# Attention and gated experts: constant rows by VectorE, counts summed by a matmul, prologue fills over four banks, first stack loaded in halves

### What is the reference?

```python
def ffn(tokens):                       # 8 experts, top 2, N = 8192 tokens
    cap = int(1.25 * N / E)            # 1280
    probs = softmax(x @ gate_w.T)
    top2_w, top2_idx = top_k(probs, 2)
    counts = bincount(top2_idx.reshape(-1), length=E)
    keep = counts <= cap               # an expert over capacity is dropped whole
    ...
    out = contrib.reshape(N, 2, H).sum(axis=1)

def attn(x):
    q, k, v = heads(x @ Wq.T + bq), heads(x @ Wkv.T + bkv)
    dots = (q * hd ** -0.5) @ k.T
    attn = softmax(where(causal, -1e9, dots))
    return (attn @ v) @ Wo.T + bo

x = x + 0.5 * ffn(layernorm(x))
x = x + attn(layernorm(x))
x = x + 0.5 * ffn(layernorm(x))
```

### What does the change do?

- The constant rows of `k_stack` are copied by VectorE and no longer by ScalarE, ahead of the v fills in the plan.
- In the prologue the fills go in turn to `misc` and the three `st` banks; the fills of v 2 and 3 and of the first gate logits move in between the `s` units, and the projections of groups 1 to 3 start at units 8, 17, ... 53 (before: 2, 11, ... 47).
- The first group's stack is loaded in two halves of columns, each as soon as its half is stored; its first 16 `s` units wait for the first half alone.
- The counts are summed over partitions by a matmul with ones into `misc` and no longer by GpSimd's all-reduce, in the last batch (unit 7) and at the end.
- The gate fills `lg0` and `lt0` stand at units 12 and 17 of the third step and 12 and 28 of the fourth (before: 7 and 12 of both).

```diff
@@ PLACE and constants @@
-    "end": (24, 26, 29, 32, 35), "top2": 17, "before": (7, 12), "xload": 0, "top0": (2, 4), "count0": 2,
-    "decide0": 10,
+    "end": (24, 26, 29, 32, 35), "top2": 17, "before": ((12, 17), (12, 28)), "xload": 0, "top0": (2, 4), "count0": 2,
+    "total0": 7, "pro_v": (1, 3), "pro_qk": (8, 17, 26, 35, 44, 53), "pro_before": (5, 12),
-PROLOGUE_FIRST, PROLOGUE_STEP = 2, 9
...
@@ step_plan @@
-        put(PLACE["before"][0], ("use", "lg0", hg - 2))
-        put(PLACE["before"][1], ("use", "lt0", hg - 2))
+        for u, what in zip(PLACE["before"][hg - 2], ("lg0", "lt0")):
+            put(u, ("use", what, hg - 2))
...
-            put(PLACE["decide0"], ("decide0",))
+            put(PLACE["total0"], ("use", "total0"))
...
@@ prologue_plan @@
-    plan += [(3, "use", "v", j) for j in range(4)] + [(3, "ones", hq) for hq in range(NG)]
+    plan += [(3, "ones", hq) for hq in range(NG)] + [(3, "use", "v", j) for j in range(2)]
+    jobs = {u: [(3, "use", "v", j)] for j, u in zip((2, 3), PLACE["pro_v"])}
+    for i, u in enumerate(PLACE["pro_qk"]):
+        for job, at in zip(project(1 + i // 2, i % 2), (u, u + 7, u + 9)):
+            jobs.setdefault(at, []).append(job)
     if spec:
-        plan += [(3, "use", what, c) for c in range(2) for what in ("lg0", "lt0")]
-    halves = [(hq, c) for hq in range(1, NG) for c in range(2)]
+        for c, u in enumerate(PLACE["pro_before"]):
+            jobs.setdefault(u, []).append((3, "use", "lg0", c))
+            jobs.setdefault(u + 2, []).append((3, "use", "lt0", c))
...
         plan.append((3, "s", 1 + u // NU, u % NU))
-        for i, half in enumerate(halves):
-            first = PROLOGUE_FIRST + i * PROLOGUE_STEP
-            plan += [job for job, at in zip(project(*half), (first, first + 7, first + 9)) if at == u]
+        plan += jobs.get(u, [])
...
@@ banks @@
+        prologue_ring = (misc, *st_bank)
+
+        def use_bank(b, n):
+
+            return misc if b >= 0 else prologue_ring[n("use") % len(prologue_ring)]
...
@@ sync, q3 @@
-                    if c == 1:
+                    if b < 0 and hq == 0:
+
+                        eng.wait_ge(sig.parts_out[c], 32)
+                        landed, cols = (sig.first_half_in, sig.stack_in[0])[c], slice(c * CW, (c + 1) * CW)
+                        for r, times, part in RUNS:
+                            rows = slice(r * HD, (r + times) * HD)
+                            eng.dma_start(q_stack[rows, hq, :, cols],
+                                          part_dram[hq, 0, 0:times, :, cols].rearrange("k (d h) c -> (k d) h c", h=HG))\
+                               .then_inc(landed, 16)
+                            for copy in range(times):
+                                rows = slice((r + copy) * HD, (r + copy + 1) * HD)
+                                eng.dma_start(k_stack[rows, hq, :, cols],
+                                              part_dram[hq, 1, part, :, cols].rearrange("(d h) c -> d h c", h=HG))\
+                                   .then_inc(landed, 16)
+                    elif c == 1:
...
@@ gpsimd @@
-            def all_counts(layer):
-                eng.wait_ge(counted, layer + 1)
-                nc.gpsimd.partition_all_reduce(total[:, :], counts[:, :], P, ADD_REDUCE).then_inc(totalled, 1)
...
-                elif kind == "count0":
-                    all_counts(0)
...
-            all_counts(1)
@@ scalar, handle (its evictions read use_bank(b, n) where they read misc) @@
-                elif kind == "ones":
-                    if sig.spec:
-                        hq = a[0]
-                        eng.wait_ge(max_rows_ready, MPARTS)
-                        rows = nc.scalar.activation(k_stack[KROWS:P, hq, :, :],
-                                                    row_of_head[:, :, :].to_broadcast([32, HG, S]), ACT.Copy)
-                        if hq == NG - 1:
-                            rows.then_inc(max_rows_ready, 1)
@@ vector @@
-            def decide(layer):
+            def decide(layer, taken):
...
-                eng.wait_ge(totalled, layer + 1)
-                vec.tensor_scalar(kept[:, 0, :], total[:, :], float(CAP), None, ALU.is_le)
+                vec.tensor_scalar(kept[:, 0, :], misc[:, 0:E], float(CAP), None, ALU.is_le).then_inc(taken, 1)
...
+                elif kind == "ones":
+                    if sig.spec:
+                        hq = a[0]
+                        eng.wait_ge(max_rows_ready, MPARTS)
+                        rows = nc.vector.tensor_copy(k_stack[KROWS:P, hq, :, :],
+                                                     row_of_head[:, :, :].to_broadcast([32, HG, S]))
+                        if hq == NG - 1:
+                            rows.then_inc(max_rows_ready, 1)
...
-                elif kind == "decide0":
-                    decide(0)
+                elif kind == "use" and a[0] == "total0":
+                    eng.wait_ge(sig.misc_full, n("use", 1))
+                    decide(0, sig.misc_free)
...
-            decide(1)
+            eng.wait_ge(totalled, 1)
+            decide(1, total_taken)
@@ tensor, fill (its matmuls write use_bank(b, n) where they wrote misc) @@
+            def total_counts():
+
+                return nc.tensor.matmul(misc[:, 0:E], v_aug[:, 0, 0, HD:VW].to_broadcast([P, P]), counts[:, :],
+                                        start=True, stop=True)
...
-                wait(eng, sig.misc_free, n("use", 1))
+                bank = use_bank(b, n)
+                if b >= 0 or what == "lt0":
+                    eng.wait_ge(sig.misc_free, n("use", 1))
+                else:
+
+                    wait(eng, sig.misc_free, n("use", 1) + 1 - len(prologue_ring))
+                    if what in ("qk", "v", "lg0"):
+                        eng.wait_ge(sig.misc_free, xt_taken[a[0] // 2 if what == "v" else a[-1]])
+                    elif what == "xt":
+                        xt_taken[a[0]] = n("use", 2)
...
+                elif what == "total0":
+                    eng.wait_ge(counted, 1)
+                    last = total_counts()
...
@@ tensor, handle @@
                         if b == 0 and hg == 0:
                             eng.wait_ge(max_rows_ready, MPARTS + 1)
+                            eng.wait_ge(sig.misc_free, n("use", 1))
...
-                    if u == 0:
+                    if u == 0 and b < 0 and ahead == 1:
+                        eng.wait_ge(sig.first_half_in, STACK_IN)
+                    elif u == (HALF_UNITS[0] if b < 0 and ahead == 1 else 0):
                         eng.wait_ge(sig.stack_in[hm], lin(b, STACK_IN, STACK_IN * (1 + (hg + ahead) // NG)))
...
@@ tensor, after run @@
+            eng.wait_ge(counted, 2)
+            total_counts().then_inc(totalled, 1)
```

More of the change, by code:

```diff
@@ L26 @@
 AX = mybir.AxisListType
-ADD_REDUCE = bass.bass_isa.ReduceOp.add
 B, S, D = 8, 1024, 256
@@ L278 @@
              "part2_ready", "part3_ready", "st_full", "exp_done", "sel_done", "pv_done", "o_out", "s_full",
-             "max_done", "mparts_ready", "bo_added", "out_written", "side_full", "side_free")
+             "max_done", "mparts_ready", "bo_added", "out_written", "side_full", "side_free",
+             "first_half_in")
 Walk = namedtuple("Walk", ("spec", "parts_out", "stack_in") + WALK_SEMS)
@@ L376, in program @@
         late_counts = sb("late_counts", [P, E])
-        total = sb("total", [P, E])
         kept = sb("kept", [P, 1, E])
@@ L425, in program @@
         totalled = sem("totalled")
+        total_taken = sem("total_taken")
         flag_ready = sem("flag_ready")
@@ L737, in evict @@
             def evict(sig, b, n, hg, what, *a):
-                if what in ("otr", "wo"):
+                if what in ("otr", "wo", "total0"):
                     return
                 eng.wait_ge(sig.misc_full, n("use", 1))
+                bank = use_bank(b, n)
                 if what == "v":
@@ L744, in evict @@
                     nc.scalar.activation(v_aug[:, 2 * j:2 * j + 2, :, 0:HD],
-                                         misc[:, :].rearrange("p (t h d) -> p t h d", t=2, d=HD), ACT.Copy)\
+                                         bank[:, :].rearrange("p (t h d) -> p t h d", t=2, d=HD), ACT.Copy)\
                         .then_inc(sig.misc_free, 1)
@@ L753, in evict @@
                     for dst in (qk32[:, :], parts[:, c, 0, :]):
-                        last = nc.scalar.activation(dst, misc[:, :], ACT.Identity, bias=qk_bias[:, hq:hq + 1],
+                        last = nc.scalar.activation(dst, bank[:, :], ACT.Identity, bias=qk_bias[:, hq:hq + 1],
                                                     scale=qk_scale[:, :])
@@ L759, in evict @@
                     t0 = c * CW + 2 * j * P
-                    nc.scalar.activation(x_t[:, :, t0:t0 + 2 * P], pair_view(misc), ACT.Copy).then_inc(sig.misc_free, 1)
+                    nc.scalar.activation(x_t[:, :, t0:t0 + 2 * P], pair_view(bank), ACT.Copy).then_inc(sig.misc_free, 1)
                 elif what == "xg":
```

(44 more changed lines are left out.)

### Where does the old version spend its time?

The page is one execution under the profiler, slowest core; times in us unless marked ns, Lnnn a source line. Parts: engine busy times, 40 slices in busy tenths (PEclk is TensorE's granted clock), DMA queues, the critical chain, the costliest instruction groups (busy, mean ns, idle before and its releaser), DMA issues.

```text
span 1426.2 us, 24417 instructions
## 1 busy us (share of the span) xinstructions
PE 1271.6 (89%) x8352; PEld 548.5 (38%) x8352; DVE 1077.6 (76%) x3523; ACT 959.0 (67%) x1701; POOL 396.2 (28%) x510
## 2 busy tenths in 40 slices
PE   3479999999999999999999999999999999998883
PEld 1223333444344433444334433444334433433232
DVE  3079877878888788887888788877888788779544
ACT  1526777676777677676777677677776777666661
POOL 2032422233223322233222323232232323221110
PEclk9789999999999999999999999999999999999897
DMA  3366224254333424354332433354331343330000
GB/s 103 56 117 113 53 45 79 38 97 97 57 68 67 87 62 71 53 97 86 67 68 51 86 68 68 67 97 85 67 68 35 55 85 68 56 68 30 1 15 19
DMA packets 56343, 95.16 MB, mean 67 GB/s; under 512 B 8208, under 2 KB 49808, under 8 KB 50064
## 3 DMA queue, kind: packets, MB, share of 16 engines
q1 hardware_dynamic: 54176, 92.30, 34.5%
q10 hardware_dynamic: 2032, 1.19, 0.3%
HBM read 59.91 MB, written 33.55 MB: 66 GB/s over the span
## 4 chain that ended last, share of the span: by engine, by line
PE 61%; DVE 15%; ACT 14%; issue 6%; POOL 2%; DVEq 2%; POOLq 0%; ACTq 0%
PE o_bank L1190 15%; PE s L1171 13%; PE st L1158 11%; PE misc L1112 9%; DVE s L948 5%; ACT q_stack L781 5%; ACT probs L794 4%; PE misc L1107 4%; PE misc L1135 4%; DVE max_full L952 3%; PE misc L489 3%; ACT qk L754 2%; ACT parts L754 2%; POOL probs L664 1%; DVE o_tok L1029 1%
## 5 line engine op out<-in xcount | busy, mean ns | idle before, releaser
L794 ACT ACTIVATE probs<-st 128x512 f32<-128x512 f32 (+1 forms) x1216 | 634.0, 583 | 219.1 <-PE st L1158 125.8
L948 DVE CUSTOM_DVE_ANT_0 s<-s,causal 128x128 f32<-128x128 f32 (+3 forms) x1024 | 494.6, 503 | 177.4 <-PE s L1171 174.0
L1171 PE MATMUL s<-k_stack,q_stack 96*128 96x512 bf16 (+3 forms) x1536 | 493.6, 333 | 23.3 <-DVE max_diag L948 9.7
L1158 PE MATMUL st<-q_stack,k_stack 108*128 108x512 bf16 (+3 forms) x1536 | 486.6, 330 | 26.3 <-ACT probs L794 24.0
L952 DVE TENSOR_REDUCE max_full<-s 128x1 f32<-128x512 f32 x512 | 350.0, 684 | 34.2 <-PE s L1171 32.8
L1190 PE MATMUL o_bank<-probs,v_aug 128*17 128x512 f32 (+3 forms) x3072 | 324.8, 495 | 10.6 <-POOL probs L664 9.3
L664 POOL TENSOR_SCALAR_AFFINE_SELECT probs<-probs 128x512 f32<-128x512 f32 x256 | 163.6, 644 | 526.5 <-ACT probs L794 526.3
L1171 PEld LDWEIGHTS s<-k_stack,q_stack 96*128 96x128 bf16 x1536 | 149.5, 98 | 383.1 <-DVE max_diag L948 175.3
L1158 PEld LDWEIGHTS st<-q_stack,k_stack 108*128 108x128 bf16 x1536 | 150.2, 98 | 149.1 <-ACT probs L794 61.3
L676 POOL TENSOR_TENSOR qk<-qk,parts 128x512 f32<-128x512 f32 x64 | 74.2, 1160 | 336.7 <-ACT parts L754 336.7
L781 ACT ACTIVATE q_stack<-misc 12x2048 bf16<-12x2048 f32 x64 | 119.7, 1870 | 37.7 <-PE misc L1141 36.3
(11 more groups left out here) (87 smaller groups left out, 820.3 us busy)
## 6 DMA issues: line engine op xcount, KB each, us to landing
part_dram<-parts SPq DMA_DIRECT2D x128, 192.0 KB, 2.8
k_stack<-part_dram SPq DMA_DIRECT2D x192, 128.0 KB, 6.9
q_stack<-part_dram SPq DMA_DIRECT2D x32, 384.0 KB, 5.0
x_all<-x SPq DMA_DIRECT2D x16, 512.0 KB, 10.5
q_stack<-part_dram SPq DMA_DIRECT2D x32, 256.0 KB, 7.4
out<-x_all SPq DMA_DIRECT2D x7, 1024.0 KB, 10.6
q_stack<-part_dram SPq DMA_DIRECT2D x32, 128.0 KB, 8.8
w_qk<-wqk_t ACTq DMA_DIRECT2D x1, 512.0 KB, 5.4
```

Of the source, the lines that this page charges most:

```text
L794: nc.scalar.activation(probs[:, g % 2, h - part:h + 1, 0:width], st_bank[i % 3][:, 0:share * width] .rearrange("p (h c) -> p h c", c=width ...
L948: nc.vector.tensor_tensor_reduce(out=bank, in0=bank, in1=causal[:, CW - width:CW], scale=1.0, scalar=-BIG, op0=ALU.add, op1=ALU.max, accum ...
L1158: score = nc.tensor.matmul(st_bank[i % 3][:, part * width:(part + 1) * width], k_stack[0:KROWS + MROWS, hg, h, jb * P:(jb + 1) * P], q_sta ...
L1171: nc.tensor.matmul(s_bank[u % 3][:, 0:width], q_stack[0:KROWS, hm, h, ib * P:(ib + 1) * P], k_stack[0:KROWS, hm, h, j0:j0 + width], start= ...
```

### What were the times without the change?

| | |
|---|---|
| Median of 3 runs | 1428.04 us (1427.39 to 1428.27) |
| Profiled execution, its own time | 1428.08 us |
| Its span in the profile | 1426.2 us |
| TensorE busy | 1271.6 us (89%) |
| VectorE busy | 1077.6 us (76%) |
| ScalarE busy | 959.0 us (67%) |
| GpSimd busy | 396.2 us (28%) |
| DRAM to stack loads (page, DMA issues) | part_dram 2.8 us, k_stack 6.9 us, q_stack 5.0 to 8.8 us to landing |

### What happened to the run time?

The kernel now needs 2.4% less time.

The changed kernel takes 1393.59 us (median of 4 runs, 1392.62 to 1394.48) against 1428.15 us before: ratio 0.9759, 95% interval 0.9742 to 0.9776.

A forecast was written before the change was run, and what follows sets the result against it. The prediction held that two stretches matter, the prologue up to the first row maximum and the last batch around the totals: 1428 - 11 - 6 = 1411 us, range 1402 to 1420.

The forecast's parts named there:

- 11 us for the prologue: Up to the first row maximum: maxima start 12 to 18 us earlier, moved fills cost some 6 us, net gain 11 us.
- ScalarE's 14.1 us of constant rows set the start of the maxima: Prologue: TensorE's bank fill, and everything behind it, waits for ScalarE's rows; without this the maxima start 12 to 18 us earlier.
- The first half is there at about 45 us: Prologue: the first half's store starts at 31.9 us; with store, nine issues and landing, that stack half is there about 45 us.
- VectorE's rows take 14 us, or less if a bf16 copy is quicker: Prologue: four copies at 3.4 us from about 37 us leave VectorE free at about 51 us, or near 45 if quicker.
- the price of that instruction: Last batch: GpSimd's 6.0 us before the all-reduce and 7.7 us before the next rstd are switching to it and back.
- The last batch gains 6 us: Around the totals: the ones-matmul removes TensorE's 5.9 us idle, a wait for the counts gives a little back; gain 6 us.
- its inputs were ready: Last batch: GpSimd's inputs were ready during the 6.0 us before the all-reduce and 7.7 us before the next rstd.
- The v and gate fills between the maxima cost 6 us: Prologue: two v fills and the gate fills, moved behind the maxima's start, cost TensorE some 6 us, partly waits for VectorE.
- The moved gate fills of the middle batches count as nothing: Middle batches: the gate fills' new places were counted as no gain and no loss in the sum.

### Why the prediction missed: half of the gain lay where it did not look

**Main cause.** The change gained 34.6 us because it shortened the chain from the start of the program to the first row maximum (65.62 to 35.83 us) and freed a wait in two steps of every middle batch. Taking its parts back one at a time cost: 10.6 us with the counts summed by GpSimd's all-reduce again, 10.3 us with the first stack loaded whole, 8.0 us with one bank for the prologue's fills, 6.6 us with the gate fills at their old places, and -2.4 us with the constant rows on ScalarE again. Together that is 33.1 of the 34.6 us, but each difference is known to some 3 us only, and parts measured alone need not add up: with one bank the first maximum came late in part because VectorE's constant rows stood behind the late parts. No single part is the cause. By these figures the two largest are the loading by halves and the removal of the all-reduce, and the part that gave the change its first words, the constant rows by VectorE, gained nothing in the changed kernel.

The prediction's sum was 11 us for the prologue, 6 us for the last batch and nothing for the rest; by the traces it was 27.1, 2.5 and 4.4 us. The steps that failed are the start of the program and the middle batches, both put at nothing, the loading by halves, which had no term, and the last batch, sized too large. Its 11 us do not follow from its own terms either: VectorE free at 45 to 51 us and the stack there at 45 put the first maximum 15 to 21 us earlier and not 12 to 18, and 12 to 18 less the 6 us of fills is 6 to 12 us, with 11 near the upper end.

**ScalarE's 14.1 us of constant rows set the start of the maxima.** True of the kernel before: with the rows alone moved to VectorE it ran in 1422.7 us, 6.4 us faster. But the prediction gave this step 12 to 18 us of earlier start, and in that run the first maximum came 5.9 us earlier. Behind ScalarE stood the next limit, the landing of the whole stack, at 59.4 us. And in the changed kernel the engine no longer mattered for the start of the first batch: with ScalarE writing the rows again it took 1390.7 us against 1393.6.

**The first half is there at about 45 us.** TensorE's first matmul on the stack ran at 33.94 us, 11 us earlier than reckoned. The store of the first half began 9.3 us earlier (31.92 to 22.66 us), and 8.3 of these come from the start of the program; from that store to the matmul it took 11.3 us, where the prediction had reckoned 13. So this landing was sized nearly right from its store on. What it did not price is what the halves are worth. With the first stack loaded whole the kernel took 10.3 us more: the loads were issued 6.1 us later, and nine whole ones were used 13.2 us after the first issue where nine half-sized ones needed 7.8 us.

**VectorE's rows take 14 us, or less if a bf16 copy is quicker.** 9.85 us. The sum had no term for what they do to a neighbour: GpSimd's subtraction of 1.16 us took 3.25 us while they ran, in the changed kernel and in the kernel before with the rows on VectorE, and 1.16 us with the rows on ScalarE. The subtraction is slow only beside the copies; why, no run here shows.

**The step that was left out: the start of the program.** 12.9 us passed on GpSimd between its memsets and its first mask, and the first normalised tile waited for it until 18.47 us. The prediction took two gaps of GpSimd in the last batch, 6.0 us ahead of the all-reduce and 7.7 us behind it, as the price of that instruction, and did not carry the thought to the largest gap on the engine. Putting the all-reduce back brought a gap of 12.67 us back at the start, and 8.4 us of time before the last batch. All three traces with an all-reduce have this gap, the five without it do not.

**The last batch gains 6 us.** 2.5 us by the traces, 1.8 us in the run with the all-reduce back. From the first o_raw of the last batch to that of its last step it took 113.4 to 115.4 us in the five traces without the all-reduce and 116.6 to 117.9 us in the three with it, so single traces leave 1.2 to 4.4 us. Two readings failed. First, "its inputs were ready" is false of the gap ahead of the all-reduce: VectorE finished the counts at 1317.71 us and the all-reduce began at 1318.82, so that most of the 6.0 us was a wait for VectorE; with the all-reduce put back, the view names VectorE's counts as what ended that wait. Behind the all-reduce it is true for 5.1 us: the next step of the normalisation had its input at 1323.01 us and began at 1328.11 (4.2 us late with the all-reduce put back, 0.1 us without it). What GpSimd does in the 5.1 and 4.2 us behind the all-reduce, and in the 12.9 us at the start, no run here shows. Second, the term took all of TensorE's idle time around the stall, 5.9 us in 16. In the first 7 us of it the changed kernel's TensorE is as idle without the stall (4.75 us busy, before 4.73). Idle time beside a stall belongs to the stall only if it goes when the stall goes.

**The v and gate fills between the maxima cost 6 us.** About 1 us: from the first maximum to the first scores it took 44.7 us before and 45.6 after. TensorE was busy for 35.7 us of that before and 36.8 after, VectorE for 33.2 and 34.4, and TensorE's granted clock was higher, 0.85 of full on average against 0.77; how much of the small cost is the clock's doing was not measured apart.

**The moved gate fills of the middle batches count as nothing.** 6.6 us when put back, 0.4 to 0.5 us at each third and each fourth step, seven times. At its old place, unit 7 of a step, the fill stood two units behind a projection in the same bank; with those places TensorE's loads for the scores waited 2.7 us for exponentials in the third step of batch 3, with the new ones 1.5 us. The net difference of the two traces over these batches is smaller, 4.4 us: at the end of batch 1 and the start of batch 4 the changed kernel gives 0.7 to 0.8 us back. All six traces with the rows on VectorE are longer there and the two with the rows on ScalarE are not. At the first of these places a pause of VectorE of 0.44 us without a releaser falls on another of its instructions; why a copy in the prologue moves it is open.

### What carries over to other kernels?

Look at the longest idle time of each engine from the start of the program on, and ask of every gap without a releaser whether a rare instruction anywhere in the program makes it: an all-reduce first used at 1300 us cost 8.4 us at the start. Before calling a gap a stall, find the instruction that made its input and compare its end with the gap's end. When a wait is taken away, price the wait that ends just behind it before taking the whole as gain, and let a first load go as soon as its first piece is stored. A fill that comes twice in each of seven batches is worth a row in the sum even at half a microsecond.

### What did the runs show of the hardware?

- With GpSimd's all-reduce, used twice, the first mask of the program ran at 14.3 to 14.6 us (three traces); without it at 1.9 us. The first tensor_scalar of GpSimd behind the all-reduce began 4.2 to 5.1 us behind its input (the same three), and 0.1 us without it (the kernel after).
- A GpSimd subtraction of 128x512 took 1.16 us alone and 3.25 us beside VectorE's bf16 copies of 32x4096, which took 2.46 us each (9.85 for four); the same rows took ScalarE 3.5 us each.
- A projection (four matmuls of 128x512, fp32) took 1.96 us in the changed kernel at 20.82 us, where the windows give a granted clock of 1.00, and 3.75 us with one bank at 23.65 us, where they give 0.50. Behind the projection before it TensorE had been busy for 1.0 of 2.7 us in the first case and for 1.45 of 4.5 us, with three pauses for evictions, in the second.
- The second projection of the program took 1.95 to 1.96 us in the five traces with four banks and 3.41, 3.75 and 3.78 us in the three with one. The granted clock does not go with this throughout: it was 1.00 beside the 3.41 us of the kernel before, and 1.00 beside its first projection and that of the kernel after, 3.75 us each.
- In the kernel after TensorE was idle from 26.2 to 33.9 us; the granted clock was 1.00 up to 28 us, 0.50 from 30 to 38 and 1.00 from 40 to 42.
- Loads of 64 KB landed in 2.9 us (median of 12), those of 128 KB in 7.0 us (median of 186), in the kernel after.
